# A four-layer graph network on eight cores: the steps of all four compute engines in another order

### What is the reference?

```python
# L0: mean over neighbours
deg = jnp.sum(adj, axis=-1, keepdims=True)
agg = jnp.einsum('bij,bjf->bif', adj, x) / jnp.maximum(deg, EPS)
out = relu(jnp.einsum('bnf,of->bno', jnp.concatenate([x, agg], axis=2), W))
# L1: one softmax weight for each node
w = jnp.sum(scores * adj_matrix, axis=-1, keepdims=True)   # scores = q k^T * inv_scale
out = jax.nn.softmax(w, axis=1) * v
# L2: three graph convolutions, relu behind the first two
support = jnp.einsum('bnf,fh->bnh', x, W);  jnp.einsum('bnm,bmh->bnh', adj, support) + b
# L3: attention gives a transition matrix, diffused over three hops
e = leaky_relu(sj[:, None, :] + si[:, :, None] + ab[0])
alpha_matrix = A * jnp.exp(e)
transition = alpha_matrix / (jnp.sum(alpha_matrix, axis=-1, keepdims=True) + 1e-12)
for k in range(Wk.shape[0]):
    H = H + Xk @ Wk[k] + bk[k]
    Xk = jnp.einsum('bij,bjd->bid', transition, Xk)
out = relu(H)
```

### Which lines change?

The four lists hold the same entries in another order; the code that carries out the steps, with its waits, buffers and the taking of banks in turn, is the same. The diff replaces nearly all rows of the lists; here are their first and last rows, with all that lies between cut.

```diff
 TENSOR = """
-    turn0/0 turn0/1 sage_y/0 sage_y/1 turn0/2 sage0/0 sage1/0 sage_y/2 turn0/3 sage0/1 sage1/1 sage0/2 turn0/4
-    sage_y/3 sage1/2 sage_y/4 turn1/0 sage1/3 sage0/3 turn1/1 qkv1/0 qkv0/0 qkv1/1 turn0/5 adj_k/0 qkv0/1
-    logit_row/0 turn1/2 sage0/4 sage1/4 adj_k/1 prob_col/0 sage_y/5 logit_row/1 turn0/6 qkv1/2 turn1/3 qkv0/2
...
-    diff_z/3 gcn0/7 trans/4 gcn1/7 diff_y1/5 diff_y0/5 diffuse0/3 diffuse1/3 att_rows/5 turn3/6 diff_z/4 diff_y0/6
-    diff_y1/6 trans/5 diffuse1/4 diffuse0/4 att_rows/6 turn3/7 diff_z/5 diff_y1/7 diff_y0/7 trans/6 diffuse0/5
-    att_rows/7 diff_z/6 diffuse1/5 trans/7 diffuse1/6 diff_z/7 diffuse0/6 diffuse0/7 diffuse1/7
+    turn0/0 turn0/1 sage_y/0 sage_y/1 turn0/2 sage1/0 sage0/0 turn0/3 sage_y/2 sage1/1 sage0/1 turn0/4 sage_y/3
+    turn1/0 sage1/2 sage0/2 qkv1/0 sage_y/4 qkv0/0 sage0/3 turn1/1 turn0/5 sage1/3 adj_k/0 sage1/4 logit_row/0 qkv1/1
+    sage_y/5 prob_col/0 qkv0/1 turn0/6 sage0/4 adj_k/1 turn1/2 sage1/5 sage0/5 turn1/3 logit_row/1 qkv1/2 qkv0/2
...
+    diff_z/3 att_rows/5 gcn0/7 gcn1/7 trans/4 diffuse1/3 turn3/6 diffuse0/3 diff_z/4 diff_y0/6 diff_y1/6 trans/5
+    diffuse1/4 att_rows/6 diffuse0/4 turn3/7 diff_z/5 diff_y1/7 diff_y0/7 diffuse1/5 att_rows/7 trans/6 diff_z/6
+    diffuse0/5 diffuse0/6 trans/7 diff_z/7 diffuse1/6 diffuse0/7 diffuse1/7
 """.split()
 SCALAR = """
-    split/0 scale0/0 adj_hi/0 adj_hi/1 turn0/0 scale0/1 split/1 turn0/1 split/2 sage_y/0 scale0/2 turn0/2 sage_y/1
-    scale0/3 sage0/0 sage1/0 adj_hi/2 sage_y/2 turn0/3 scale0/4 sage0/1 sage1/1 split/3 turn0/4 split/4 split/5
...
-    trans/4 scale3/6 diff_y1/5 diff_y0/5 att_rows/5 turn3/6 exponent/5 diff_z/4 transition/5 trans/5 diff_y1/6
-    scale3/7 diff_y0/6 att_rows/6 turn3/7 exponent/6 diff_z/5 transition/6 trans/6 diff_y1/7 diff_y0/7 att_rows/7
-    exponent/7 diff_z/6 transition/7 trans/7 diff_z/7
+    scale0/0 split/0 scale0/1 turn0/0 split/1 adj_hi/0 split/2 turn0/1 adj_hi/1 sage_y/0 scale0/2 scale0/3 turn0/2
+    split/3 sage1/0 sage0/0 sage_y/1 turn0/3 adj_hi/2 scale0/4 sage_y/2 sage1/1 adj2_hi/0 adj_hi/3 sage0/1 turn0/4
...
+    trans/4 exponent/5 turn3/6 transition/5 diff_z/4 scale3/7 diff_y0/6 att_rows/6 diff_y1/6 trans/5 turn3/7
+    exponent/6 diff_z/5 transition/6 diff_y1/7 trans/6 att_rows/7 exponent/7 diff_y0/7 diff_z/6 transition/7 trans/7
+    diff_z/7
 """.split()
 VECTOR = """
-    stats0/0 moments0/0 degree/0 degree_inv/0 degree/1 stats0/1 degree_inv/1 moments0/1 scale0/0 split/0 stats0/2
-    moments0/2 turn0/0 degree/2 degree/3 degree_inv/2 stats0/3 turn0/1 split/1 moments0/3 degree_inv/3 sage_y/0
-    stats0/4 degree/4 degree/5 moments0/4 degree_inv/4 turn0/2 degree_inv/5 sage_y/1 stats0/5 stats0/6 degree/6
...
-    turn3/6 diff_y0/5 alpha/5 row_inv/5 diff_z/4 att_col1/6 diffuse1/3 att_col0/6 diffuse1/4 trans/5 diff_y1/6
-    diff_y0/6 leaky/6 turn3/7 alpha/6 row_inv/6 diff_z/5 diffuse0/4 att_col0/7 att_col1/7 trans/6 leaky/7 diff_y1/7
-    alpha/7 row_inv/7 diffuse0/5 diff_z/6 diffuse1/5 diff_y0/7 trans/7 diff_z/7 diffuse1/6 diffuse0/6 diffuse0/7
-    y0/7 diffuse1/7 y1/7
+    stats0/0 degree/0 degree_inv/0 moments0/0 stats0/1 degree/1 moments0/1 stats0/2 degree_inv/1 scale0/0 split/0
+    stats0/3 turn0/0 degree/2 degree/3 split/1 degree_inv/2 turn0/1 moments0/2 split/2 moments0/3 stats0/4 stats0/5
+    degree_inv/3 degree/4 moments0/4 degree_inv/4 sage_y/0 moments0/5 turn0/2 degree/5 split/3 sage_y/1 stats1/0
...
+    leaky/5 trans/4 gcn1/7 gcn0/7 stats3/7 alpha/5 row_inv/5 diffuse0/3 turn3/6 moments3/7 att_col0/6 diff_z/4
+    diffuse1/3 att_col1/6 diffuse1/4 diff_y1/6 trans/5 leaky/6 turn3/7 diff_y0/6 alpha/6 diff_z/5 row_inv/6 diffuse0/4
+    att_col1/7 att_col0/7 trans/6 diff_y1/7 leaky/7 alpha/7 row_inv/7 diff_z/6 diff_y0/7 diffuse0/5 diffuse0/6 trans/7
+    diffuse1/5 diff_z/7 diffuse1/6 diffuse0/7 y0/7 diffuse1/7 y1/7
 """.split()
 GPSIMD = """
-    rstd0/0 rstd0/1 adj_lo/0 rstd0/2 rstd0/3 adj_lo/1 rstd0/4 x1/0 adj_lo/2 x1/1 rstd1/0 adj_lo/3 rstd1/1 x1/2
-    adj_lo/4 rstd0/5 x1/3 rstd1/2 rstd0/6 rstd1/3 x1/4 adj_lo/5 rstd0/7 adj_lo/6 rstd2/0 x1/5 rstd1/4 adj_lo/7
...
-    adj2_lo/7 rstd3/6 x3_bias/3 y/2 rstd3/7 y/3 x3_bias/4 y/4 x3_bias/5 y/5 x3_bias/6 x3_bias/7 y/6
+    rstd0/0 rstd0/1 adj_lo/0 adj_lo/1 rstd0/2 rstd0/3 rstd0/4 x1/0 adj_lo/2 rstd1/0 rstd0/5 x1/1 adj_lo/3 adj2_lo/0
+    rstd1/1 x1/2 adj_lo/4 rstd0/6 x1/3 rstd1/2 rstd1/3 adj_lo/5 rstd2/0 x1/4 x1/5 rstd1/4 rstd0/7 adj_lo/6 rstd1/5
...
+    rstd3/6 adj2_lo/7 x3_bias/4 x3_bias/5 y/2 rstd3/7 x3_bias/6 x3_bias/7 y/3 y/4 y/5 y/6
 """.split()
```

More of the change, by code:

```diff
@@ L40 @@
 TENSOR = """
-    turn0/0 turn0/1 sage_y/0 sage_y/1 turn0/2 sage0/0 sage1/0 sage_y/2 turn0/3 sage0/1 sage1/1 sage0/2 turn0/4
-    sage_y/3 sage1/2 sage_y/4 turn1/0 sage1/3 sage0/3 turn1/1 qkv1/0 qkv0/0 qkv1/1 turn0/5 adj_k/0 qkv0/1
-    logit_row/0 turn1/2 sage0/4 sage1/4 adj_k/1 prob_col/0 sage_y/5 logit_row/1 turn0/6 qkv1/2 turn1/3 qkv0/2
-    sage1/5 sage0/5 prob_col/1 adj_k/2 sage_y/6 near1/0 logit_row/2 qkv1/3 turn0/7 qkv0/3 prob_col/2 hid1/0 sage0/6
-    near1/1 turn1/4 adj_k/3 sage_y/7 near2/0 hid1/1 logit_row/3 qkv1/4 sage1/6 qkv0/4 hid2/0 sage1/7 near1/2
@@ L46 @@
[L46 to L50, removed]
@@ L51 @@
-    diff_y1/2 diff_y0/2 near2/6 trans/1 gcn1/4 diffuse1/0 supp3/5 diffuse0/0 att_rows/2 diff_z/1 near1/7 turn3/3
-    hid2/6 gcn0/5 diffuse1/1 diffuse0/1 hid1/7 trans/2 turn3/4 diff_y1/3 gcn1/5 diff_y0/3 supp3/6 near2/7 att_rows/3
-    diff_y1/4 diff_z/2 hid2/7 gcn0/6 diff_y0/4 diffuse1/2 att_rows/4 gcn1/6 trans/3 diffuse0/2 supp3/7 turn3/5
-    diff_z/3 gcn0/7 trans/4 gcn1/7 diff_y1/5 diff_y0/5 diffuse0/3 diffuse1/3 att_rows/5 turn3/6 diff_z/4 diff_y0/6
-    diff_y1/6 trans/5 diffuse1/4 diffuse0/4 att_rows/6 turn3/7 diff_z/5 diff_y1/7 diff_y0/7 trans/6 diffuse0/5
@@ L56 @@
-    att_rows/7 diff_z/6 diffuse1/5 trans/7 diffuse1/6 diff_z/7 diffuse0/6 diffuse0/7 diffuse1/7
+    turn0/0 turn0/1 sage_y/0 sage_y/1 turn0/2 sage1/0 sage0/0 turn0/3 sage_y/2 sage1/1 sage0/1 turn0/4 sage_y/3
+    turn1/0 sage1/2 sage0/2 qkv1/0 sage_y/4 qkv0/0 sage0/3 turn1/1 turn0/5 sage1/3 adj_k/0 sage1/4 logit_row/0 qkv1/1
+    sage_y/5 prob_col/0 qkv0/1 turn0/6 sage0/4 adj_k/1 turn1/2 sage1/5 sage0/5 turn1/3 logit_row/1 qkv1/2 qkv0/2
+    sage_y/6 prob_col/1 adj_k/2 near1/0 qkv0/3 turn1/4 logit_row/2 sage1/6 sage0/6 qkv1/3 hid1/0 turn0/7 adj_k/3
@@ new lines @@
+    qkv0/4 turn1/5 prob_col/2 logit_row/3 sage_y/7 near1/1 near2/0 qkv1/4 hid1/1 adj_k/4 prob_col/3 qkv0/5 qkv1/5
+    sage1/7 hid2/0 near2/1 near1/2 sage0/7 supp3/0 adj_k/5 turn1/6 logit_row/4 hid1/2 hid2/1 qkv0/6 prob_col/4
+    logit_row/5 gcn1/0 qkv1/6 gcn0/0 near2/2 near1/3 supp3/1 turn1/7 adj_k/6 hid1/3 prob_col/5 logit_row/6 near1/4
+    hid2/2 gcn0/1 qkv0/7 hid1/4 prob_col/6 gcn1/1 near2/3 qkv1/7 turn3/0 supp3/2 adj_k/7 hid2/3 logit_row/7 near1/5
+    gcn1/2 gcn0/2 diff_y0/0 near2/4 diff_y1/0 hid1/5 turn3/1 att_rows/0 supp3/3 hid2/4 near1/6 diff_y0/1 near2/5
@@ new lines @@
+    prob_col/7 gcn0/3 diff_y1/1 turn3/2 hid1/6 att_rows/1 hid2/5 supp3/4 trans/0 gcn1/3 diff_y1/2 near2/6 diff_y0/2
+    diff_z/0 att_rows/2 gcn1/4 gcn0/4 near1/7 supp3/5 hid2/6 diffuse1/0 gcn0/5 trans/1 diffuse0/0 turn3/3 gcn1/5
+    hid1/7 diff_z/1 diff_y1/3 diff_y0/3 diffuse1/1 turn3/4 diffuse0/1 near2/7 att_rows/3 supp3/6 diff_y1/4 diff_y0/4
+    trans/2 diff_z/2 gcn0/6 gcn1/6 att_rows/4 hid2/7 diffuse0/2 diffuse1/2 turn3/5 trans/3 supp3/7 diff_y1/5 diff_y0/5
+    diff_z/3 att_rows/5 gcn0/7 gcn1/7 trans/4 diffuse1/3 turn3/6 diffuse0/3 diff_z/4 diff_y0/6 diff_y1/6 trans/5
@@ L57 @@
+    diffuse1/4 att_rows/6 diffuse0/4 turn3/7 diff_z/5 diff_y1/7 diff_y0/7 diffuse1/5 att_rows/7 trans/6 diff_z/6
+    diffuse0/5 diffuse0/6 trans/7 diff_z/7 diffuse1/6 diffuse0/7 diffuse1/7
 """.split()
 SCALAR = """
-    split/0 scale0/0 adj_hi/0 adj_hi/1 turn0/0 scale0/1 split/1 turn0/1 split/2 sage_y/0 scale0/2 turn0/2 sage_y/1
-    scale0/3 sage0/0 sage1/0 adj_hi/2 sage_y/2 turn0/3 scale0/4 sage0/1 sage1/1 split/3 turn0/4 split/4 split/5
-    adj_hi/3 sage_y/3 sage0/2 sage1/2 adj_hi/4 turn1/0 sage_y/4 sage1/3 split/6 turn1/1 sage0/3 scale0/5 adj_hi/5
@@ L62 @@
[L62 to L71, removed]
@@ L72 @@
-    scale2/7 exponent/2 diff_z/1 supp3/5 turn3/3 near1/7 hid2/6 hid2_hi/6 scale3/4 transition/2 turn3/4 hid1/7
-    trans/2 diff_y1/3 near2/7 att_rows/3 diff_y1/4 supp3/6 diff_y0/3 exponent/3 diff_z/2 hid2/7 transition/3
-    hid2_hi/7 diff_y0/4 att_rows/4 adj2_hi/7 trans/3 scale3/5 exponent/4 supp3/7 turn3/5 transition/4 diff_z/3
-    trans/4 scale3/6 diff_y1/5 diff_y0/5 att_rows/5 turn3/6 exponent/5 diff_z/4 transition/5 trans/5 diff_y1/6
-    scale3/7 diff_y0/6 att_rows/6 turn3/7 exponent/6 diff_z/5 transition/6 trans/6 diff_y1/7 diff_y0/7 att_rows/7
@@ L77 @@
-    exponent/7 diff_z/6 transition/7 trans/7 diff_z/7
+    scale0/0 split/0 scale0/1 turn0/0 split/1 adj_hi/0 split/2 turn0/1 adj_hi/1 sage_y/0 scale0/2 scale0/3 turn0/2
```

(65 more changed lines are left out.)

### What did one profiled run look like?

One profiled execution on the slowest core, in us unless ns is written; L12 is line 12 of the kernel. 1 busy time (PEld: TensorE's weight loads), 2 busy tenths in 40 slices (PEclk: granted clock), 3 DMA queues, 4 the chain that ended last, 5 costly groups with the idle time before them and its releaser, 6 DMA issues.

```text
span 193.6 us, 4307 instructions; the slowest of 8 cores (192.2 to 193.6 us)
## 1 busy us (share of the span) xinstructions
PE 178.1 (92%) x1388; PEld 173.0 (89%) x1388; DVE 155.6 (80%) x502; ACT 123.8 (64%) x291; POOL 97.1 (50%) x174
## 2 busy tenths in 40 slices
PE   6429999998999999999899997999999999999892
PEld 6419999898998999889899996999999999999892
DVE  2286969999988899999989789888577778777734
ACT  2075788776875586367757797386773795676510
POOL 1375468867575353075509668004826213742372
PEclk9955999999999999999999999999999999999999
DMA  4899985200000400000000000000011000101113
GB/s 122 214 289 266 295 212 75 78 3 0 0 3 0 110 3 0 2 0 0 3 0 5 0 0 3 0 0 5 2 54 59 0 0 3 54 3 54 56 54 110
DMA packets 12918, 10.37 MB, mean 54 GB/s; under 512 B 992, under 2 KB 12768, under 8 KB 12896
## 3 DMA queue, kind: packets, MB, share of 16 engines
q1 hardware_dynamic: 12896, 10.10, 19.1%
HBM read 8.00 MB, written 2.10 MB: 52 GB/s over the span
## 4 chain that ended last, share of the span: by engine, by line
PE 55%; DVE 24%; issue 6%; POOL 5%; DMA 4%; ACT 4%; SPq 1%; DVEq 0%; ACTq 0%; POOLq 0%
PE bank L865 15%; PE bank L866 15%; PE bank L867 15%; DMA x<-in_x_dram 4%; PE bank L881 4%; PE bank L974 3%; DVE z_s L666 3%; DVE x L738 3%; DVE stats L645 2%; POOL rstd L375 2%; DVE near_lo_s L686 2%; DVE score_s L626 1%; ACT z_s L478 1%; DVE alpha_s L800 1%; DVE hT_lo_s L694 1%
## 5 line engine op out<-in xcount | busy, mean ns | idle before, releaser
L369 POOL TENSOR_SCALAR var_eps<-mean_var 128x2 f32<-128x2 f32 x32 | 8.5, 265 | 62.6 <-DVE mean_var L653 61.9
L865 PE MATMUL bank<-w_hop_lo,hT_hi_s 128*128 128x256 f32 (+1 forms) x96 | 28.2, 294 | 1.3 <-DVE hT_lo_s L694 1.3
L645 DVE BATCH_NORM_STATS2 stats<-x 128x6 f32<-128x256 f32 x64 | 23.7, 412 | 5.0 <-DMA x<-in_x_dram 4.8
L866 PE MATMUL bank<-w_hop_hi,hT_lo_s 128*128 128x256 f32 (+1 forms) x96 | 27.1, 282 | 0.0
L867 PE MATMUL bank<-w_hop_hi,hT_hi_s 128*128 128x256 f32 (+1 forms) x96 | 26.9, 281 | 0.0
L375 POOL TENSOR_TENSOR rstd<-var_eps,minus_half 128x2 f32<-128x2 f32 x32 | 23.8, 743 | 0.7
L881 PE MATMUL bank<-ident,z_s 128*128 128x128 f32 x96 | 15.5, 287 | 6.8 <-ACT z_s L478 6.0
L478 ACT ACTIVATE z_s<-x,shift,rstd 128x256 f32<-128x256 f32 x32 | 17.4, 594 | 6.1 <-POOL shift L389 6.1
L465 ACT ACTIVATE hT_hi_s<-bank 128x512 fp32r<-128x512 f32 x24 | 14.3, 596 | 8.1 <-PE bank L881 7.9
L865 PEld LDWEIGHTS bank<-w_hop_lo,hT_hi_s 128*128 128x128 f32 x96 | 18.1, 189 | 1.3 <-issue 1.3
L881 PEld LDWEIGHTS bank<-ident,z_s 128*128 128x128 f32 x96 | 11.6, 147 | 8.3 <-ACT z_s L478 6.6
(11 more groups left out here) (153 smaller groups left out, 672.7 us busy)
## 6 DMA issues: line engine op xcount, KB each, us to landing
x<-in_x_dram SPq DMA_DIRECT2D x7, 256.0 KB, 6.9
out_dram<-x SPq DMA_DIRECT2D x7, 256.0 KB, 2.1
adj<-in_adj_dram SPq DMA_DIRECT2D x4, 256.0 KB, 6.8
adjT<-in_adj_t_dram SPq DMA_DIRECT2D x4, 256.0 KB, 7.2
qkv_s<-in_w_t_dram SPq DMA_DIRECT2D x2, 256.0 KB, 7.8
hid_s<-in_w_dram SPq DMA_DIRECT2D x2, 256.0 KB, 6.2
floored_s<-in_wk_dram SPq DMA_DIRECT2D x2, 256.0 KB, 9.8
x<-in_x_dram SPq DMA_DIRECT2D x2, 128.0 KB, 2.7
```

What stands on the lines that cost most here:

```text
L645: last = nc.vector.bn_stats(stats[l][j][:, g, :], xs[j][:, g, :])
L865: nc.tensor.matmul(out_ap, lh, rl, start=start, stop=False, skip_group_check=True)
L866: nc.tensor.matmul(out_ap, ll, rh, start=False, stop=False, skip_group_check=True)
```

### How long did it take before?

| what | us |
|---|---|
| time, median of 3 runs (lowest to highest) | 195.25 (195.18 to 195.5) |
| span of the profiled execution, slowest core (all cores) | 193.6 (192.2 to 193.6) |
| TensorE matmul busy (PE) | 178.1 |
| VectorE busy (DVE) | 155.6 |
| ScalarE busy (ACT) | 123.8 |
| GpSimd busy (POOL) | 97.1 |

### What did the forecast say?

The prediction took TensorE as the limit over most of the span. Fill +0.4, tail -0.6 and middle -0.1 us summed to about -0.3 us, giving 195.0 us, range 193.2 to 197.2 us.

### Did it help?

The edit saved 2.5% of the run time.

With the steps in the new order the kernel took 190.42 us (median of 4 runs, 189.64 to 190.9) beside 195.26 us: a ratio of 0.9753, 95% interval 0.9727 to 0.978, so 4.8 us faster. The cores' spans were 192.2 to 193.6 us before and are 186.4 to 187.9 us now.

The account below looks back on a forecast made before the run.

Parts of the forecast that it names:

- the middle: From 80 to 120 us, where TensorE idles 2.5 us and VectorE is nearly full: small win, about -0.1 us.
- the fill: Kernel's start: statistics reach GpSimd later, so sage_y/0 comes 0.1 to 0.7 us later: +0.4 us.
- the tail: Kernel's end: about 4.4 us of products cover trans/7's 0.6 us wait for ScalarE's transition: -0.6 us.
- The rival for slower: VectorE's full stretch: a moved step repeatedly stalls TensorE, some 2 us, giving 197.3 us; slower overall 0.39.

### Why was the prediction wrong?

The forecast was 195.0 us, in a range of 193.2 to 197.2 us; the kernel took 190.42 us. The direction held and the size did not. The step that failed is the middle of the span, put at -0.1 us: the forecast had no term for VectorE standing beside GpSimd, and TensorE won 5.8 us from 40 to 120 us. The direction was luck in part: what the forecast did name came out at 1.3 us lost in the fill and 0.7 us won in the tail, which alone would have left the kernel no faster.

**The main cause.** In the order before, VectorE's instructions with two inputs in on-chip memory, and its scalings, kept meeting GpSimd's large sums and stood, busy by the profile but held up, until these were about through: 11.5 us of lengthening (time beyond the usual length of an instruction's form) in all, 7.3 us of it between 60 and 120 us, where VectorE ended TensorE's waits of 0.5, 0.7 and 1.3 us. The new order has 1.2 us there. With the old order kept and 24 GpSimd sums of about 1.3 us replaced by powers of 128x2 values that keep GpSimd as busy (97.9 us beside 97.1) the kernel took 190.5 us, 4.6 us less, where the new order gave 4.8; with the same replacement the new order took 190.06 us, so that the two orders differed by 0.4 us. With four of the 24 sums replaced in the old order, those that met VectorE between 70 and 94 us, the kernel took 192.68 us, about 2.6 us less. No run moved GpSimd's sums alone, with all else in the old order.

The Trainium skill, page "SBUF — State Buffer", section "Who interferes with whom", states that VectorE and GpSimd share one port pair, held as an exclusive lock: an instruction of VectorE with two inputs in on-chip memory contends with one of GpSimd that reads there, and beside one of VectorE in a two-port mode, whichever of the two engines issues first has the pair for its whole instruction and the other "fully blocks". The trace agrees on the large instructions: the two instructions of attend (which adds the weighted values to x) take 0.96 us undisturbed and took 2.36 us beside a sum and a low part of the adjacency. On small ones it disagrees: 20 of 20 VectorE instructions of the kinds that stand, beside a 0.7 us power of 128x2 values, which also reads on-chip memory, stayed within 0.03 us of their usual length, and there the measurement decides.

**The middle (-0.1 us forecast): the step that failed.** The forecast took VectorE as full by its work, 19.66 of 20 us from 80 to 100 us, and the 2.5 us that TensorE idles by its busy time from 80 to 120 us as all that an order could win there, of which it expected little. VectorE's busy time held 2.9 us of standing from 80 to 100 us alone. And TensorE's loss (starts of matmuls further apart than the median of their form) is more than its idle time: from 80 to 100 us it idled for 1.30 us, but 136 matmuls were issued where the new order issues 159, and from 40 to 120 us the distances between starts sum to 7.3 us of loss before and 1.5 us after, 5.8 us won.

**The fill (+0.4 us forecast): right way, too small.** GpSimd's shift, which the first scaling needs, came at 10.6 us on the slowest core (forecast 10.1), VectorE's half of that scaling at 11.3 us (forecast 12.3), and the first matmul of sage_y, layer 0's first product of the transposed values, at 15.29 us beside 15.06 us (medians of the cores 14.66 and 14.22 us), within the 0.1 to 0.7 us worked out, though two of the times on the way were off in opposite directions. But the lateness went on behind it: the third turn0, in which TensorE transposes the scaled values of a pair, started at 21.24 us beside 20.26 us, after a wait of 0.50 us for ScalarE's z (the scaled values), and up to 25 us TensorE had issued 100.5 matmuls (median of the cores) beside 111.5. At 0.12 us each, the distance of such matmuls at the full granted clock, that is 1.3 us lost by this estimate.

**The tail (-0.6 us forecast): as it came.** The last trans step's wait for ScalarE's transition, 0.6 us, is gone, and TensorE's loss after 180 us fell from 0.7 us to 0.

**The rival for slower**, steps that VectorE takes too late in its full stretch, did not come: the view of TensorE's waits lists none behind the fill. Its 197.3 us did not follow from its own terms either: 2 us of stalls on 195.25 us, with 0.4 us for the fill, give 197.65 us, and less the 0.6 us of the tail 197.05 us.

Together: 1.3 us lost in the fill, 5.8 us won from 40 to 120 us, 0.6 us from 25 to 40 us and 0.7 us in the tail, about 5.8 us by these sums, where the last matmul starts 5.2 us earlier (183.3 beside 188.5 us, median of the cores) and the time fell by 4.8 us. The difference of these is not accounted for.

### What carries over to other kernels?

A busy engine may be standing: compare the mean of an instruction's form with its median or shortest (725 ns beside 480 ns for attend here) before its busy time is taken as work. Where VectorE is the limit, the lengths seen here speak for laying GpSimd's large instructions beside VectorE's steps that read a bank or take statistics, and not beside those with two inputs in on-chip memory, nor beside scalings from on-chip memory to on-chip memory; a forecast that only counts dependencies and usual lengths misses this. And read TensorE's loss from the matmuls issued in a stretch (136 beside 159 here), not from its idle time alone (1.30 us).

### What did the runs show of the hardware that was not expected?

- A VectorE instruction with two inputs in on-chip memory, beside a GpSimd sum of 128x512 values, took up to 1.56 us where it takes 0.48 us alone; beside a GpSimd power of 128x2 values, 0.7 us long, it took its usual time.
- VectorE's scalings from on-chip memory to on-chip memory stood too, though they have one such input: 1.36 us where 0.40 us is usual for 128x256 values, and 1.0 us where 0.15 us is usual for 128x2. Its steps that read a bank, and its batch statistics, stayed within 0.04 us of their usual length beside the same sums.
- GpSimd's instructions are longer in such meetings too: its sum, usually 1.29 us, took 1.45 us beside two attends at 86.43 us in the kernel before.
- GpSimd, busy for half of the span, can still be late: with four more powers, each waiting for the one ahead, at each of three places of its list (3.97 us at the first), the new order took 3.7 us more (194.1 beside 190.42 us), while VectorE's lengthening from 60 to 100 us stayed at 0.5 us.
